# Dense chunks' second residual: from a VectorE add to an identity product on PE and a copy out of PSUM on ScalarE

**Profiler page.** One profiled execution on the slowest core, in us unless ns is written; L12 is line 12 of the kernel. 1 busy time (PEld: TensorE's weight loads), 2 busy tenths in 40 slices (PEclk: granted clock), 3 DMA queues, 4 the chain that ended last, 5 costly groups with the idle time before them and its releaser, 6 DMA issues.

```text
span 2556.8 us, 26754 instructions
## 1 busy us (share of the span) xinstructions
PE 1254.4 (49%) x6540; PEld 987.3 (39%) x6540; DVE 1819.7 (71%) x7324; ACT 919.1 (36%) x2569; POOL 1559.1 (61%) x1451
## 2 busy tenths in 40 slices
PE   1374554565533666654444434666650454555520
PEld 0364443444422444533443334555540333233320
DVE  3588978879673888764555663788878645899960
ACT  0375453544422344223333323665540444100100
POOL 2777867776027877306777405777505777457776
PEclk9855877877865777575777666666665677877765
DMA  4411232232216233224111102233321221101110
GB/s 92 108 26 26 61 79 64 69 91 52 69 45 138 55 78 78 54 57 98 25 36 36 44 21 61 58 78 79 76 57 24 54 55 38 40 12 39 40 40 19
DMA packets 76077, 145.30 MB, mean 57 GB/s; under 512 B 43080, under 2 KB 53243, under 8 KB 67059
## 3 DMA queue, kind: packets, MB, share of 16 engines
q1 hardware_dynamic: 30801, 118.87, 18.8%
q0 software_dynamic: 45136, 24.90, 4.5%
HBM read 106.61 MB, written 64.65 MB: 67 GB/s over the span
## 4 chain that ended last, share of the span: by engine, by line
DVE 38%; PE 21%; ACT 14%; POOL 11%; issue 9%; DMA 5%; SPq 1%; DVEq 0%; ACTq 0%; POOLq 0%
DVE Y L1672 10%; POOL out L598 9%; DVE st L1548 8%; ACT dbuf L1054 6%; PE psT L727 5%; DMA din<-in_x 3%; ACT Y L1054 3%; ACT HT L1035 2%; DVE dbuf L1578 2%; PE psM L771 2%; DVE dbuf L1581 2%; POOL Xs L591 2%; PE psO L749 2%; PE psM L790 1%; DVE tmpA L1488 1%
## 5 line engine op out<-in xcount | busy, mean ns | idle before, releaser
L591 POOL DMA_INDIRECT Xs<-xt,rep_i x600 | 675.3, 1126 | 523.5 <-DMA xt<-bx 341.6
L1035 ACT ACTIVATE HT<-psT 128x500 f32<-128x500 f32 (+1 forms) x456 | 260.5, 576 | 868.5 <-PE psT L727 868.3
L727 PE MATMUL psT<-ident,dbuf 125*128 125x125 f32 x800 | 166.2, 360 | 361.8 <-DVE dbuf L1581 279.5
L591 POOL DMA_INDIRECT Y<-gt,rep_i x200 | 211.0, 1055 | 167.3 <-DMA gt<-bs 106.7
L1672 DVE TENSOR_TENSOR_SCAN Y<-same,Y 125x40 f32<-125x40 f32 x1600 | 302.4, 272 | 1.2
L727 PEld LDWEIGHTS psT<-ident,dbuf 125*128 125x128 f32 x800 | 123.7, 188 | 423.9 <-DVE dbuf L1581 266.8
L595 POOL DMA_INDIRECT Xs<-in_x,src_i x200 | 225.4, 1127 | 60.8 <-issue 60.8
L727 PE MATMUL psT<-ident,Y 125*128 125x125 f32 x400 | 85.0, 359 | 220.7 <-DVE Y L1581 134.8
L598 POOL DMA_INDIRECT out<-xdg,sct_i x120 | 133.1, 1109 | 87.1 <-DVE mcol L1286 50.8
L1046 ACT ACTIVATE sm<-sm,epsc 125x32 f32<-125x32 f32 (+2 forms) x88 | 28.2, 320 | 409.3 <-DVE sm L1555 409.3
L749 PEld LDWEIGHTS psO<-BW,HT 128*125 128x125 f32 x1000 | 155.4, 224 | 24.0 <-ACT HT L1035 18.6
(11 more groups left out here) (442 smaller groups left out, 3384.9 us busy)
## 6 DMA issues: line engine op xcount, KB each, us to landing
din<-in_x SPq DMA_DIRECT2D x25, 960.0 KB
out<-dbuf SPq DMA_DIRECT2D x50, 480.0 KB
xdg<-xt SPq DMA_DIRECT2D x16, 1200.0 KB
xt<-xdg SPq DMA_DIRECT2D x11, 1200.0 KB
Xs<-xt,rep_i POOLq DMA_INDIRECT x600
ea_s<-in_edge_attr SPq DMA_DIRECT2D x1, 6250.0 KB, 23.2
Y<-ea_s SPq DMA_DIRECT2D x5, 1200.0 KB
gt<-tmpA SPq DMA_DIRECT2D x5, 1200.0 KB
```

The costliest lines, as they stand in the source:

```text
L591: nc.gpsimd.indirect_dma_start(dst, None, table, bass.IndirectOffsetOnAxis(ap=index[:, t:t + 1], axis=0), bounds_check=highest[rows], oob_ ...
L727: last = nc.tensor.transpose(bank[:, q * P:(q + 1) * P], pairs(src, col + 2 * q), ident[0:P, 0:P])
L1035: nc.scalar.activation(HT[:, k % 2, 0:n * P], psT[k % 2][:, 0:n * P], ACT.Copy).then_inc(s_ht, 1)
```

**Old kernel.**

| | before |
|---|---|
| time, median of 3 runs | 2559.17 us (2558.04 to 2560.11) |
| profiled execution, its time | 2558.42 us |
| span in the trace | 2556.8 us |
| PE busy | 1254.4 us (49%), 6540 instructions |
| VectorE (DVE) busy | 1819.7 us (71%), 7324 instructions |
| ScalarE (ACT) busy | 919.1 us (36%), 2569 instructions |
| GpSimd (POOL) busy | 1559.1 us (61%), 1451 instructions |
| the chain that ended last | DVE 38%, PE 21%, ACT 14%, POOL 11%, issue 9%, DMA 5% |

**Task.**

```python
h = jnp.maximum(_layernorm(x, axis=-1), 0.0)
x = x + _L0_gnn_ref(h, edge_index, ...)       # dense part: h @ W + bias, scaled by degree
...
h = jnp.maximum(_layernorm(x, axis=-1), 0.0)
x = x + _L2_gnn_ref(h, ..., src, dst, 1, 3)   # relu(h @ W_self + h_neigh @ W_neigh + bias)
...
```

**Modification.** In `relu` on PE the bank of a unit is opened with a product of the identity and the unit's eight columns of dout, ahead of the wait for YT, and the transposes and the bias are added to it. ScalarE copies the finished bank of unit k - 3 to dout at the start of its round k, in one round more than before, and signals the new semaphore unit_evacuated; the store waits for that. VectorE adds nothing in `chunk_relu`: it waits until two of the chunk's units are complete in PSUM and goes on. A taker of a bank ("ou" VectorE, "oe" ScalarE) is remembered, so that PE waits for the right one before it opens the bank again.

```diff
--- before.py
+++ after.py
@@ -314,9 +314,9 @@
     s_y = sem("mid_evacuated")
     s_o = sem("unit_ready")
     s_ou = sem("unit_used")
+    s_oe = sem("unit_evacuated")
     s_dl = sem("dense_loaded")
     s_df = sem("dense_input_free")
-    s_dr = sem("dense_result_ready")
     s_ds = [sem("dense_result_stored_a"), sem("dense_result_stored_b")]
     s_sum = sem("stage_sums_ready")
     s_st = sem("stage_done")
@@ -409,7 +409,7 @@
 
                 c = see.value("dr") // 2
                 for z in range(2):
-                    sp.wait_ge(s_dr, see.add("dr"))
+                    sp.wait_ge(s_oe, DU // 2 * see.add("dr"))
                     for lo, hi in PARTS:
                         sp.dma_start(out_v[lo:hi, c * DC + HC * z:c * DC + HC * (z + 1), :], dout[lo:hi, HC * z:HC * z + HC, :]).then_inc(s_ds[z], 16)
 
@@ -732,12 +732,15 @@
                 pe.wait_ge(s_ht, see.add("ht"))
                 return HT[:, (see.value("ht") - 1) % 2, :]
 
-            def free_bank():
-
-                k = see.value("u")
-                see.add("u")
+            takers = []
+
+            def free_bank(taker="ou"):
+
+                k = len(takers)
                 if k >= len(ring):
-                    pe.wait_ge(s_ou, k - len(ring) + 1)
+                    old = takers[k - len(ring)]
+                    pe.wait_ge({"ou": s_ou, "oe": s_oe}[old], takers[0:k - len(ring) + 1].count(old))
+                takers.append(taker)
                 return ring[k % len(ring)]
 
             def bias(bank, r, n=UC // 2):
@@ -771,11 +774,13 @@
                         nc.tensor.matmul(psM[(k - 1) % 2][:, 0:4 * P], BW[:, W_SELF, :], evacuated()[:, 0:4 * P],
                                          start=True, stop=True).then_inc(s_m, 1)
                     if k >= 2:
-                        bank = free_bank()
+                        bank = free_bank("oe")
+                        nc.tensor.matmul(bank[0:P, :], ident[0:P, 0:P],
+                                         dout[:, UC * (k - 2):UC * (k - 1), :].rearrange("p c d -> p (c d)"), start=True, stop=False)
                         pe.wait_ge(s_y, see.add("y"))
                         for q in range(UC // 2):
                             nc.tensor.matmul(bank[0:P, 128 * q:128 * q + 128], YT[:, (k - 2) % 2, q * P:(q + 1) * P],
-                                             ident[:, :], is_transpose=True, start=(q == 0), stop=False)
+                                             ident[:, :], is_transpose=True, start=False, stop=False)
                         nc.tensor.matmul(bank[0:P, :], ones_b[:, :], parts_b[:, r:r + 1, :].to_broadcast([128, UC, D]),
                                          start=False, stop=True).then_inc(s_o, 1)
 
@@ -1071,16 +1076,19 @@
             def relu(units, dst, src, name, scales):
 
                 scales_of(name)
-                for k in range(units + 2):
+                for k in range(units + 3):
+                    if k >= 3:
+                        act.wait_ge(s_o, see.add("o"))
+                        cut = dout[:, UC * (k - 3):UC * (k - 2), :]
+                        nc.scalar.activation(cut, unit_rows(ring[(see.value("o") - 1) % len(ring)]), ACT.Copy).then_inc(s_oe, 1)
                     if VU <= k < units:
                         normed(dst, src, scales, UC * k, UC).then_inc(s_h, 1)
                     if 1 <= k <= units:
                         free[evac()] = (s_m, see.value("m") + k)
-                    if k >= 2:
+                    if 2 <= k <= units + 1:
                         act.wait_ge(s_m, see.value("m") + k - 1)
                         nc.scalar.activation(YT[:, (k - 2) % 2, 0:4 * P], psM[(k - 2) % 2][:, 0:4 * P], ACT.Relu, bias=b2c[:, 0:1]).then_inc(s_y, 1)
                 see.add("m", units)
-                see.add("o", units)
 
             def mlp(units, n=UC // 2, root_at=None):
 
@@ -1273,7 +1281,7 @@
                 chain(ins)
                 settle()
 
-            marks = {"gate": (0, s_gate), "set": (1, s_set), "df": (2, s_df), "dr": (3, s_dr), "ct": (4, s_ct),
+            marks = {"gate": (0, s_gate), "set": (1, s_set), "df": (2, s_df), "ct": (4, s_ct),
                      "xu": (6, s_xu), "st": (7, s_st), "xa": (8, s_xa), "fin": (13, s_fin), "hv": (14, s_hv)}
             see.add("gate", 2)
 
@@ -1596,9 +1604,10 @@
 
             def used(ins):
                 ins.then_inc(s_ou, 1)
+                see.add("ou")
 
             def all_used():
-                dve.wait_ge(s_ou, see.value("o"))
+                dve.wait_ge(s_ou, see.value("ou"))
 
             def add_units(rows, base, units):
 
@@ -1638,10 +1647,8 @@
 
             def chunk_relu():
 
-                for z in range(2):
-                    half = dout[:, HC * z:HC * z + HC, :]
-                    add_units(half, half, DU // 2)
-                    mark("dr")
+                dve.wait_ge(s_o, see.add("o", VU))
+                see.add("o", DU - VU)
 
             def src_stats(stage, g):
                 both(dve, s_gx, 16 * HALF * (stage * G + g + 1))
```

**Forecast.** Bound by whichever of PE, ScalarE and VectorE is last in a short chain. Plus 140 us for 20 exposed relus, minus 10 for four hidden ones: 2559 + 130, about 2690 us, range 2640 to 2730.

**Outcome.** New time over old: 1.0526, so slower.

The kernel became slower: median 2709.14 us (2685.64 to 2717.43, 4 runs) against 2559.64 us (2558.04 to 2567.3, 4 runs) before, a ratio of 1.0526 (95% interval 1.047 to 1.0581). The profiled execution took 2717.12 us, its span is 2715.5 us against 2556.8, so the difference between the two traces is 158.7 us, a little more than the 149.5 us between the medians.

The account below looks back on a forecast made before the run.

Parts of the forecast that it names:

- where ScalarE's copy stands in its program: Each relu: copying unit 0 ahead of unit 3's normalization makes ScalarE and PE alternate, 10 us longer per relu.
- The first part: Relu, ScalarE: the copy waits for finished unit 0, so normalization of unit 3 starts 5.1 us late.
- The second part: Relu, after unit 3's normalization: every round is serial between ScalarE and PE, last unit at about 2114.9 instead of 2104.8.
- three equal rounds of 4.4 us: Relu after unit 0: each round serial, copy 0.7, HT eviction 0.6, its product 1.0, identity 1.0, transposes 0.7, bias 0.4 us.
- The gain of taking chunk_first out of the chain: End of each relu: VectorE's chunk_first (2.5 us) overlaps the rest, giving back some 3 us a relu.
- The four chunks of stage 0 with hidden relus: First chunks of stage 0's groups: results lay ready, so VectorE wins about 2.6 us each, minus 10 us in all.
- The sizes of PE's and ScalarE's new instructions: PE gets 100 fp32 products 512 wide, 1.00 us a pair at high clock; ScalarE 100 copies of about 0.6 us.
- one price, plus 7 us, for each of the 20 relus that were called exposed: Last stage, stages 1 and 3, and after the second chunk of each stage 0 group: 20 relus, 140 us.
- The one relu of stage 2: Stage 2: its relu is in neither the 20 exposed nor the 4 hidden chunks, so no time was given.
- The strongest way to the other side: Whole kernel: other work hides longer relus, only VectorE's 25 times 2.7 us shows, half on the path: 2525 us; faster: 0.03.

**Why the prediction was right in total, and where a step missed.**

The forecast was 2690 us (2640 to 2730) for a kernel that took 2559 us; measured were 2709 us. Three words are used below. A relu is the relu layer of one dense chunk, which goes through in four units (unit 0 to unit 3). The 25 of them are spread over the kernel's stages 0 to 3, between the edge work, and the last five stand in a row. And chunk_first is VectorE's normalization of the next chunk's first two units.

**The main cause: where ScalarE's copy stands in its program.** The forecast said that the copy of a finished unit, at the start of ScalarE's round, would hold up the normalization of unit 3 until unit 0 had gone through all of PE's products, and that the engines would then alternate instead of overlapping. The first part happened, and that the order is the cause is shown by one edit: with the same instructions, but the copy behind the evictions of its round, the kernel took 2541.6 us, 1.0% less than before, while the change as it was took 5.3% more. In the last stage, which has none of the two-layer products whose clock is told of below, the edit took 42.9 us off (585.9 to 543.0). In a relu of the last chunks unit 3 was normalized 10.6 us behind the first transpose, 5.4 before, so 5.2 us late (5.1 were forecast). A relu, from the eviction of unit 0 to its last bias product, took 17.8 us on average, 8.3 before and 10.7 with the copy moved: 9.5 us longer, where 10 were forecast.

The second part held only at first, and the forecast of 10 us owes something to luck. It had three equal rounds of 4.4 us after unit 0. In the relu looked at, they took 7.85, 3.79 and 2.17 us from copy to copy, 13.8 against 13.2 in all. The first was longer, as the normalization of unit 3 (2.75 us) stood in it and PE's products ran partly at the low clock; by the last, PE's identity product ran ahead of ScalarE's copy again. The two errors nearly cancelled.

The Trainium skill, PSUM — Partial Sum Buffer, section Engine vs sequencer instructions, says that the queues of ScalarE, VectorE and GpSimd are strict FIFO. By that rule, a wait at the head of the round holds all that is behind it, and the trace agrees: ScalarE stood 4.59 us before a copy while the source of the next normalization lay ready.

**The gain of taking chunk_first out of the chain**, forecast as 3 us a relu, came: before, PE began the next chunk's transposes 2.8 us after the last bias product, now without a pause. In the last stage a relu grew by 11.0 us, and chunks 21 to 23 came every 49.6 to 50.3 us instead of 41.9 to 42.6, so 7 to 8 us later each, where 7 were forecast.

**The four chunks of stage 0 with hidden relus** were to win 2.6 us each from VectorE's adds. The distances to the next relu shrank by 2.6 to 3.1 us.

**The sizes of PE's and ScalarE's new instructions** were right: 1.02 us for an identity product of 512 columns where the clock was high (1.91 us in a stretch where it was low), 0.60 us for a copy. The identity product alone, with VectorE copying instead of adding, cost 2.0% (2622.5 us), part of it by the clock: a real but smaller cost, and not what made the change a loss, since with the copy moved it is more than paid for. Without the product, but with the copy at the head, the kernel was still 2.1% slower than before.

**The step that failed: one price, plus 7 us, for each of the 20 relus that were called exposed, and none for the clock.** By stages the sum was 25, 35, 0, 35 and 35 us for stages 0, 1, 2, 3 and the last; measured were 21.5, 66.9, 5.0, 24.4 and 40.9. Three terms were off.

- In stage 1 the forecast had no term for TensorE's clock. The relus cost 27 us there, less than the 35 forecast, but the two-layer products that follow them in this stage mostly stayed at the low clock, 1.2 GHz: the work of 16 us took 27, in groups 0, 1, 2 and 4, where before only group 3 did. That was 40 of the stage's 66.9 us, a quarter of the whole loss. With twelve filler products in PE's pause ahead of groups 0 to 3, groups 0 and 1 ran at or near the high clock and stage 1 was 36.9 us shorter; but group 2 stayed low, and group 4, which got none, ran high as well. With the copy moved, and also without the identity products, all five groups ran at 0.90 to 0.95 in the traced execution. Without fillers the clock was low in the first products of fast and slow groups alike; then it rose within the first unit, some units later, or not at all, and what decides that isn't settled.
- In stage 3 a relu cost 5 us and not 7. The relus there grew by 8.7 us on average, not 10, likely since PE's clock was higher in them (0.80 to 0.90, against 0.72 to 0.80 in the last stage's), and some 3 us came back by chunk_first. The first of the five cost only 1.1 us: VectorE also did 5.2 us of statistics beside its end, which before stood behind it.
- The one relu of stage 2 had no price and no reason for that. It cost 5.0 us.

By stages the misses are -4, +32, +5, -11 and +6 us, 29 in all. Without the clock's 40 us the loss between the traces would have been some 119 us, against 130 forecast and 158.7 measured. So the relus alone come near the forecast. That the clock's part, which the forecast didn't see, still left the total inside the range was luck.

The strongest way to the other side, that other work hides the longer relus nearly everywhere, was not met: only in four chunks of stage 0 was the result ready long before it was needed.

The Trainium skill, Perfetto Trace Analysis, section Optimizing Scalar/DVE Operations, says that work may be offloaded from a saturated DVE to Scalar. The runs bear that out with a condition. VectorE was the busiest engine, though at 71% not saturated over the whole span. With its part handed over, the time fell from 1.0199 of the kernel before (identity product, VectorE copying the banks) to 0.9897, part of that by the clock in stage 1; but only with the copy behind the work that PE was waiting for. At the head of the round it was 1.0526.

**What to carry to other kernels.**

When an operation moves to another in-order engine, its place in that engine's round matters more than its length: 100 copies of 0.6 us, with nothing else changed, cost some 160 us at the head of the round (5.3% slower against 1.0% faster). Part of that came by the clock of another phase, in the traces 51 of 197.7 us; in the last stage, without such a phase, the order cost 8.6 us for every four copies. Ask of every wait put into such a program what behind it doesn't need it, and who waits for that; a copy that only frees a buffer and feeds a store belongs behind the evictions that feed PE. And read the granted clock of the phases that the change doesn't touch: here the same products ran at the other clock level, for a reason that stays open, and that was 40 us.

**What the runs showed of the hardware that was not expected.**

The same two-layer products of `mlp` ran near the high clock (16 us for four units, granted clock 0.90 to 1.00) or at 0.50 from end to end (27 us), though PE was busy for 26.9 to 27.0 us of these 27; some changed level on the way (group 3 of the kernel after rose in its third unit, and four groups of the kernel with the identity product alone lay at 0.56 to 0.78). PE's first lines of `mlp` before the change, group 1 and then group 3:

```profile
923.92 1.10 PE L727 MATMUL psT<-ident,Y 125*128 125x125 f32 x4 [12.34 <-DVE mcol L1286]
...
925.75 2.04 PE L790 MATMUL psM<-HT,W 64*128 64x500 f32 x4 [0.74 <-ACT HT L1035]
...
931.13 1.11 PE L790 MATMUL psM<-HT,W 64*128 64x500 f32 x4
...
1052.38 1.09 PE L727 MATMUL psT<-ident,Y 125*128 125x125 f32 x4 [12.21 <-DVE mcol L1286]
...
1054.21 2.04 PE L790 MATMUL psM<-HT,W 64*128 64x500 f32 x4 [0.74 <-ACT HT L1035]
```

Both begin slow after a pause of 12 us. In group 1 the clock had risen by the second unit (1.11 us for four instructions instead of 2.04); in group 3 the window above stays at 0.50. In the kernel with filler products ahead of these layers (L790 there) group 2 stayed low as well, after a short pause:

```profile
1016.07 10.46 PE L790 MATMUL psM<-BW,ident 128*128 128x512 f32 x24
1029.43 0.99 PE L727 MATMUL psT<-ident,Y 125*128 125x125 f32 x4 [2.90 <-DVE mcol L1296]
1031.16 2.04 PE L797 MATMUL psM<-HT,W 64*128 64x500 f32 x4 [0.74 <-ACT HT L1042]
```

So a PE without gaps stayed at the low level for a whole phase. The Trainium skill, TensorE: Matmul & The Clock Gate, section What's actually happening, says that an idle PE is throttled to 1.2 GHz and that activity releases the throttle. The first half agrees with the trace (2.04 us in the first unit after 12 us of pause, 1.11 later); for the second, the slow phases of 27 us show that the release can fail to come.

The times also spread more with the change (2685.6 to 2717.4 us, 1.2%) than before it in the same session (0.4%), but the kernel before spread by 0.8% in the session of the experiments. One low phase more or less is worth 11 us, and which phases were low was seen only in the profiled executions, so that this makes the spread is not shown.
